# Attention in two halves with the experts between them, and the gathers moved into the second half

## The diff under test

The attention block becomes a function that is called twice, for batches 0 to 3 ahead of the experts and for batches 4 to 7 behind them. In the first half two scatters are issued per step in place of one. In the second half two gathers are issued per step, and the work of the fourth block is done by VectorE (`combine`, `finish`) and ScalarE (tanh in place of silu: silu(y) = 0.5 y (1 + tanh(y/2))) within the steps; only the last two tiles are finished behind it. The fourth block's loop is gone. The second norm no longer makes a second normalised and turned copy of x: the mean of xn is nearly zero, so it is a factor per token (`again`), which cancels in q and k but for the small constant (`eps_q`, `eps_k`) and is multiplied into v; `g_norm` is applied when the batch is taken from `xn_t`.

```diff
+                then(nc.vector.reciprocal(var_back[:, :], var_eps[:, :]))
+                then(nc.vector.tensor_tensor(var_norm[:, :], meanvar[:, :, 1], var_back[:, :], ALU.mult))
+                nc.vector.tensor_scalar(var_again[:, :], var_norm[:, :], EPS, None, ALU.add).then_inc(var_ready, 1)
...
-                moments(range(TILES))
...
-                normed(xa_rows, range(TILES), xa_ready)
...
-                            src = xa_rows[:, at, c * P:(c + 1) * P]
-                            last = nc.tensor.transpose(ps_xn[i][:, c, t * P:(t + 1) * P], src, ident[:, :])
...
-                        last = nc.scalar.activation(xa_t[:, c, of_batch(b, N)], ps_xn[i][:, c, :], ACT.Copy, scale=g_col[:, c:c + 1])
...
+        def attend(tag, B0, gathers, x_back=None, result=None):
...
+            def steps(eng, step):
+                for b in range(B0, B0 + 2):
+                    for hp in range(HP):
+                        step(b, hp)
+                with eng.Fori(B0 + 2, B0 + NB_A) as b:
+                    for hp in range(HP):
+                        step(b, hp)
+                for hp in range(LATE):
+                    step(B0 + NB_A, hp)
...
+            def finish(dve, tile, i, count):
+                dst = result[:, i, :]
+                nc.vector.scalar_tensor_tensor(dst, shared_y[:, tile, :], 0.5, attn_out[:, tile, :], ALU.mult, ALU.mult).then_inc(finish_step, 1)
+                dve.wait_ge(finish_step, count)
+                nc.vector.tensor_tensor(dst, dst, x_back[:, tile, :], ALU.add).then_inc(finished, 1)
...
@@ ScalarE, second half
+                        if gathers and hp % 2 == 0 and live(b, hp, 4):
+                            act.wait_ge(sum_step, TOPK * (TOPK * (b - B0) + hp // 2 - 1))
+                            nc.scalar.activation(tanh[:, i, :], total[:, i, :], ACT.Tanh, scale=0.5).then_inc(tanh_done, 1)
...
@@ VectorE, second half, in each step ahead of q_norm
+                    def combine(dve, b, hp):
+                        i, half = (hp // 2) % 2, hp % 2
+                        at = TOPK * (b - B0) + hp // 2
+                        if half == 0 and started(b):
+                            nc.vector.tensor_copy(gate_now[:, i:i + 1, :], gates[:, tile_at(b, hp, 0), :])
+                            nc.vector.tensor_copy(slot_now[:, i:i + 1, :], slots[:, tile_at(b, hp, 0), :]).then_inc(slots_now, 1)
+                        if half == 1 and live(b, hp, 5):
+                            dve.wait_ge(tanh_done, at - 1)
+                            nc.vector.scalar_tensor_tensor(shared_y[:, tile_at(b, hp, 2), :], tanh[:, i, :], 1.0, total[:, i, :], ALU.add, ALU.mult).then_inc(gate_kept, 1)
+                        if live(b, hp, 2):
+                            j = 1 - i
+                            dve.wait_ge(picked_in[j][half], 32 * (2 * (b - B0) + (hp // 2 + 1) // 2))
+                            for k in range(2 * half, 2 * half + 2):
+                                base = shared_y[:, tile_at(b, hp, 1), :] if k == 0 else total[:, j, :]
+                                nc.vector.scalar_tensor_tensor(total[:, j, :], picks[:, j, k, :], gate_now[:, j, k:k + 1], base, ALU.mult, ALU.add).then_inc(sum_step, 1)
+                        if half == 1 and live(b, hp, 9):
+                            dve.wait_ge(out_normed, b)
+                            finish(dve, tile_at(b, hp, 4), i, at - 3)
...
@@ VectorE, both halves
+                            for c in range(KC):
+                                last = nc.vector.scalar_tensor_tensor(xs_lo[:, c, :], xn_t[:, c, batch_cols(b)], g_col[:, c:c + 1], xs_hi[:, c, :].bitcast(F32), ALU.mult, ALU.subtract)
+                            nc.vector.tensor_tensor(kv_rows[:, :, DH:2 * DH], ps_kv[:, :, DH:2 * DH], bcast(again[:, batch_tiles(b)].unsqueeze(2), [P, TT, DH]), ALU.mult).then_inc(v_scaled, 1)
...
@@ GpSimd, behind q_scale of each step
-                        nc.gpsimd.indirect_dma_start(slot_x, bass.IndirectOffsetOnAxis(slot_stage[:, i, k:k + 1], 0), row_stage[:, i, :], None)
+                            for k in range(2 * (hp % 2), 2 * (hp % 2) + 2):
+                                if gathers:
+                                    nc.gpsimd.indirect_dma_start(picks[:, i, k, :], None, slot_y, bass.IndirectOffsetOnAxis(slot_now[:, i, k:k + 1], 0)).then_inc(picked_in[i][hp % 2], 16)
+                                else:
+                                    nc.gpsimd.indirect_dma_start(slot_x, bass.IndirectOffsetOnAxis(slot_stage[:, i, k:k + 1], 0), row_stage[:, i, :], None).then_inc(rows_sent[i], 16)
```

More of the change, by code:

```diff
@@ L567, in build @@
-        QT = 2 * TT
[L568 to L603, removed]
+        sh_loaded = [sem(f"sh_loaded{k}") for k in range(3)]
+        rows_sent = [sem(f"rows_sent{i}") for i in range(2)]
+        x_again = sem("x_again")
+        out_stored = [sem(f"out_stored{i}") for i in range(2)]
+        NB_A = B // 2
@@ L605, in build @@
+        shared_y = x_sb
+        QT = 2 * TT
+        pick_f = sbuf(attention, "pick_f", [P, QT, QT])
+        pick_row = sbuf(attention, "pick_row", [P, QT, QT], F32R)
         pick_set = sem("pick_set")
@@ L648, in build @@
         out_normed = sem("out_normed")
-        sh_loaded = [sem(f"sh_loaded{k}") for k in range(3)]
+        v_scaled = sem("v_scaled")
         rows_staged = sem("rows_staged")
[L651 to L711, removed]
@@ L795, in step @@
-                    if live(b, hp, 1):
-                        pe.wait_ge(qnorm_ready, u)
-                        if hp == 1 and started(b):
-                            pe.wait_ge(kt_hi_ready, b + 1)
-                            pe.wait_ge(kt_lo_ready, b + 1)
-                        elif live(b, hp, 2):
-                            pe.wait_ge(qt_hi_ready, u - 1)
-                            pe.wait_ge(qt_lo_ready, u - 1)
-                        for h in range(2):
-                            for t in range(TT):
-                                last = nc.tensor.transpose(ps_t[:, h * N + t * P:h * N + (t + 1) * P], q_norm[:, t, h, :], ident[:, :])
-                        last.then_inc(q_turned, 1)
@@ L808, in step @@
-                    if hp == 0 and started(b):
-                        pe.wait_ge(xs_hi_ready, b + 1)
-                        pe.wait_ge(xs_ready, b + 1)
-                        if not first(b):
-                            pe.wait_ge(rec_ready, u - 2)
-                        for t in range(TT):
-                            for c in range(KC):
-                                cols = slice(t * P, (t + 1) * P)
-                                last = mm3(ps_kv[:, t, :], xs_hi[:, c, cols], xs_lo[:, c, cols],
-                                           wkv_hi[:, c, :], wkv_lo[:, c, :], c == 0, c == KC - 1)
-                        last.then_inc(kv_done, 1)
@@ L820, in step @@
-                    if started(b):
+                            if hp == 2:
+                                pe.wait_ge(kt_hi_ready, b + 1)
+                                pe.wait_ge(kt_lo_ready, b + 1)
+                            if live(b, hp, 3):
+                                pe.wait_ge(w_ready, u - 2)
+                            i = hp % 2
+                            for t in range(TT):
+                                cols = slice(t * P, (t + 1) * P)
+                                last = mm3(ps_s[:, t, :], kt_hi[:, cols], kt_lo[:, cols], qt_hi[:, i, :], qt_lo[:, i, :], True, True)
@@ new lines, in step @@
+                            last.then_inc(s_done, 1)
+                        if hp == 1 and started(b):
+                            pe.wait_ge(knorm_ready, b + 1)
+                            if not first(b):
+                                pe.wait_ge(qt_lo_ready, u - 1)
+                                pe.wait_ge(qt_hi_ready, u - 1)
+                            for t in range(TT):
+                                last = nc.tensor.transpose(ps_t[:, t * P:(t + 1) * P], k_norm[:, t, :], ident[:, :])
+                            last.then_inc(k_turned, 1)
@@ new lines, in step @@
+                        if live(b, hp, 3):
+                            if live(b, hp, 4):
+                                pe.wait_ge(rec_ready, u - 3)
+                            elif hp == 3:
+                                pe.wait_ge(pick_set, 2)
+                            if hp == 1 and started(b):
+                                pe.wait_ge(kv_copied, b + 1)
+                                pe.wait_ge(v_scaled, b + 1)
+                            pe.wait_ge(pair_hi_ready, u - 2)
+                            pe.wait_ge(pair_lo_ready, u - 2)
+                            for c in range(QT):
+                                for w in (pair_hi, pair_lo):
+                                    last = nc.tensor.matmul(sum_rows, pick_row[:, c, :], w[:, c * P:(c + 1) * P],
+                                                            start=(c == 0 and w is pair_hi), stop=(c == QT - 1 and w is pair_lo))
+                            last.then_inc(sums_done, 1)
```

(159 more changed lines are left out.)

674 lines of the change are left out of this document (310 added, 364 removed).

## What the kernel has to compute

```python
x  = L0_attn_x                        # (8, 256, 256)
xn = _layernorm(x)
# attention
xa = _layernorm(xn) * g_norm
q, k, v = heads(xa @ Wq), xa @ Wkv[:, :128], xa @ Wkv[:, 128:]
q, k = 4 * l2norm(16 * q), 4 * l2norm(k)
out = softmax(q @ k.T) @ v
s = _layernorm(out.reshape(B, N, 2048) @ Wout) * g_out
# experts
logits = xn @ Wr.T + 0.5 * dom        # dom: a small net on the mean of xn over tokens
idx, w = top4(logits + router_bias), normalised softmax scores
y = sum_k w[k] * ((silu(xn @ Wg[idx[k]]) * (xn @ Wu[idx[k]])) @ Wd[idx[k]])
y = y + sum_i (silu(xn @ Sg[i]) * (xn @ Su[i])) @ Sd[i]
return x + s * silu(y)
```

## Where the time went without the edit

| | us |
|---|---|
| median of 3 runs | 914.53 |
| the profiled execution, its time | 918.38 |
| its span in the profile | 916.5 |
| TensorE (PE) busy | 707.7 (77%) |
| VectorE (DVE) busy | 671.3 (73%) |
| ScalarE (ACT) busy | 455.5 (50%) |
| GpSimd (POOL) busy | 440.2 (48%) |

### One profiled run, no edit

How to read it: one execution, slowest core, us unless ns; L and a number is a source line. 1 busy time by engine, 2 the same in 40 slices (tenths; PEclk the granted TensorE clock), 3 DMA queues, 4 the chain that set the end, 5 groups by cost and what they waited for, 6 DMA issues and landing times. The chain is left out here.

```text
span 916.5 us, 17008 instructions
## 1 busy us (share of the span) xinstructions
PE 707.7 (77%) x5058; PEld 635.7 (69%) x5058; DVE 671.3 (73%) x1203; ACT 455.5 (50%) x1128; POOL 440.2 (48%) x378
## 2 busy tenths in 40 slices
PE   2721279999999999999999998597999999980000
PEld 2710258888898888888888887487999999970000
DVE  6699748889798898988989888363666666654665
ACT  2640057777677777767777776332333333420000
POOL 1264467677776777767767676100000000007775
PEclk9965589999999999999999999798999999995555
DMA  9990002121112211211112112477888888863443
GB/s 305 379 341 24 23 29 59 54 61 56 52 58 55 60 52 56 61 56 52 57 52 63 52 58 57 163 229 240 263 271 271 270 268 267 271 203 109 121 122 107
DMA packets 97643, 122.49 MB, mean 134 GB/s; under 512 B 9681, under 2 KB 84690, under 8 KB 97362
## 3 DMA queue, kind: packets, MB, share of 16 engines
q1 hardware_dynamic: 71938, 87.97, 31.1%
q0 software_dynamic: 6144, 16.79, 5.8%
q10 hardware_dynamic: 19536, 17.44, 5.7%
HBM read 77.99 MB, written 44.17 MB: 133 GB/s over the span
## 5 line engine op out<-in xcount | busy, mean ns | idle before, releaser
L1017 POOL TENSOR_TENSOR pair_lo<-pair_f,pair_hi 128x512 fp32r<-128x512 f32 x64 | 86.1, 1346 | 74.3 <-ACT pair_hi L903 74.3
L1318 DVE TENSOR_TENSOR he<-ps_gu,gate_e 64x256 f32<-64x256 f32 x128 | 54.6, 427 | 86.6 <-ACT gate_e L1267 85.8
L1381 POOL TENSOR_TENSOR pace<-minus_half 128x1 f32<-128x1 f32 x12 | 2.8, 232 | 238.3 <-DVE slot_now L1396 238.1
L874 ACT ACTIVATE w_f<-ps_s 128x1024 f32<-128x1024 f32 x64 | 65.7, 1026 | 95.5 <-PE ps_s L742 95.5
L973 DVE TENSOR_TENSOR w_lo<-w_f,w_hi 128x1024 fp32r<-128x1024 f32 x64 | 98.6, 1541 | 2.0 <-ACT w_hi L882 1.4
L1014 POOL TENSOR_TENSOR pair_f<-w_f 128x512 f32<-128x512 f32 x64 | 83.2, 1301 | 4.3 <-ACT w_f L874 2.3
L1031 POOL TENSOR_TENSOR q_scale<-q_var,minus_half 128x4 f32<-128x4 f32 x64 | 69.0, 1078 | 31.0 <-DVE q_var L988 29.5
L953 DVE TENSOR_TENSOR q_norm<-ps_q,q_scale 128x512 f32<-128x512 f32 x64 | 44.3, 692 | 47.1 <-POOL q_scale L1031 46.6
L740 PE MATMUL ps_q<-wq_hi,xs_hi 128*128 128x256 f32 x256 | 77.9, 304 | 0.0
L980 DVE TENSOR_TENSOR ot_lo<-ot_f,ot_hi 128x512 fp32r<-128x512 f32 x64 | 76.7, 1199 | 1.4 <-ACT ot_hi L897 1.4
L844 PE MATMUL ps_acc<-wo_hi,ot_hi 128*128 128x256 f32 x256 | 72.2, 282 | 3.2 <-DVE ot_lo L980 3.2
(11 more groups left out here) (212 smaller groups left out, 2276.4 us busy)
## 6 DMA issues: line engine op xcount, KB each, us to landing
we<-w_expert SPq DMA_DIRECT2D x128, 192.0 KB, 3.0
slot_x<-zeros SPq DMA_DIRECT2D x16, 1024.0 KB, 10.8
rec_b<-rec_line SPq DMA_DIRECT2D x64, 256.0 KB, 3.2
x_in<-slot_x SPq DMA_DIRECT2D x64, 256.0 KB, 3.6
slot_y<-y_out ACTq DMA_DIRECT2D x64, 256.0 KB, 3.6
x_sb<-x SPq DMA_DIRECT2D x8, 256.0 KB, 5.8
attn_out<-wq SPq DMA_DIRECT2D x1, 2048.0 KB, 13.6
wo_raw<-wout SPq DMA_DIRECT2D x1, 2048.0 KB, 19.1
```

The lines of the kernel that those rows point to most:

```text
L1017: nc.gpsimd.tensor_tensor(pair_lo[:, :], pair_f[:, :], pair_hi[:, :].bitcast(F32), ALU.subtract).then_inc(pair_lo_ready, 1)
```

## Forecast, written ahead of the run

The prediction took VectorE to replace TensorE as the bound in attention's second half, at some 8.1 us per step. It summed 914.5 - 85 - 8 + 25 + 32 + 3 = 881.5, predicting 882 us, 8 in 10 between 860 and 904.

## On the chip

The kernel now needs 4.0% more time.

The changed kernel takes 951.32 us (median of 4 runs, 946.84 to 953.75), the kernel before 913.94 in the same session: ratio 1.0401, 95% interval 1.0358 to 1.0444. It is 4% slower, where 4% faster was forecast.

The account below looks back on a forecast made before the run.

Parts of the forecast that it names:

- The closing stretch without TensorE goes, a second fill and drain of the attention comes: Behind the experts, moving gathers and sums into attention saves about 85 us; attention's second fill, drain and barrier cost about 25 us.
- A second transfer per step is mostly hidden, 3 us: On GpSimd in attention, a second 1 us indirect transfer per step mostly hides in the 1.2 us pair_hi wait; costs 3 us.
- VectorE bounds the second half at 8.1 us, 32 us: In the second attention half, added sums and products make VectorE the bound instead of TensorE: 1.0 us more for 32 steps.
- The forecast's way to a slower kernel: Combining between q_var and q_norm on VectorE delays TensorE: steps reach 9.3 us, time 921 us; chance of slower 0.08.
- The preparation gives 8 us: Before attention, VectorE loses 48 of 172 instructions, about 15 us, half perhaps covering other waits: 8 us off.

## Review

### Why the prediction was wrong

The main cause: the second indirect transfer per step, put behind q_scale on GpSimd, is still running when VectorE begins w_lo (the low part of the softmax weights, a subtraction of two 128x1024 tiles in SBUF), and is then held until 0.8 to 1.3 us behind w_lo's end: up to 3.1 us in place of 1.0. Behind it GpSimd's next operation comes late (pair_f, a sum over the same weights), then ScalarE, which needs pair_f before it squares q, then the next q_scale; so the attention's step goes from 7.04 to 8.66 us in the first half. With that second scatter left out, the step was 7.01 us. With all scatters in place but w_lo replaced by an equally long operation with one operand from SBUF, none was held and the step was 7.26. With the first transfer of each step moved ahead of q_scale and nothing left out, no transfer was held in either half, and the kernel took 905.23 us in place of 951.32: 1% less than the kernel before, not 4% more.

**The closing stretch without TensorE goes, a second fill and drain of the attention comes: right in sum.** 85 us off and 25 on were forecast, 60 net. What lies outside the steps and the preparation gave back about 64 us of the span; the two parts were not measured apart.

**A second transfer per step is mostly hidden, 3 us: this step failed.** The forecast set the transfer's 1 us against the 1.2 us per step that GpSimd waited, before, for ScalarE's pair_hi (the high part of pair_f). The room was there: with w_lo replaced by an equally long operation that does not collide, the step was only 0.22 us longer than before, 7 us in all. What it missed is that a change of place on GpSimd shifts which of its instructions runs beside which of VectorE's. The first half lost 52 us, 3 of them foreseen. The trace of before had a sign of it. GpSimd's pair_f took 1287 to 1311 ns in all 64 steps, while w_lo, which started after it (by 0.8 us in the step at 303 us), took 1541 ns on average, against 1.20 us where it is not held. In every step it ended about 1.1 us behind pair_f's end: w_lo waited for pair_f, and VectorE, busy 6.1 us of the 7.04 of a step, had room for that. After the change it is the second scatter that runs when w_lo starts, and GpSimd that waits; the median of w_lo falls from 1603 to 1200 ns. One step of before (start, length), then w_lo before and in the first half after (shortest, median, longest in ns):

```profile
302.66 1.31 POOL L1014 TENSOR_TENSOR pair_f<-w_f 128x512 f32<-128x512 f32 x1
303.44 1.62 DVE L973 TENSOR_TENSOR w_lo<-w_f,w_hi 128x1024 fp32r<-128x1024 f32 x1
```

```profile
L973 DVE TENSOR_TENSOR w_lo<-w_f,w_hi x64: 1202/1603/1996, 126.9 to 569.6; 128x1024 fp32r<-128x1024 f32 x64
L1040 DVE TENSOR_TENSOR a_w_lo<-a_w_f,a_w_hi x32: 1148/1200/2331, 124.9 to 396.6; 128x1024 fp32r<-128x1024 f32 x32
```

**VectorE bounds the second half at 8.1 us, 32 us: right in itself.** With the gathers left out, VectorE's sums and products made the step 8.17 us, 36 us over the 32 steps, with VectorE busy 93% of it. With the gathers the step is 8.53, 48 us: the gathers are held there as well (9 of 64 over 1.7 us), and alone, with the sums left out, they cost more than the sums, 8.68 us per step. The forecast's way to a slower kernel, the combining in the loop of the one q buffer at 9.3 us per step, did not come.

**The preparation gives 8 us: this failed too, nothing of it shows.** The first step starts at 116.7 us, before at 116.4. VectorE's second normalisation (16 operations, 5.25 us) did go, but it had filled a wait for the small matmuls of the net on the mean of xn. In VectorE's timeline (start, length) before:

```profile
35.74 5.25 DVE L430 TENSOR_SCALAR parts<-x_sb,meanvar,rstd 128x256 f32<-128x256 f32 x16
41.56 0.19 DVE L458 TENSOR_TENSOR task<-ps_small,b_b 128x32 f32<-128x32 f32 x1 [0.56 <-PE ps_small L377]
```

After:

```profile
36.47 1.22 DVE L427 TENSOR_REDUCE x_sum<-xn_t 128x4 f32<-128x1024 f32 x1 [3.69 <-ACT xn_t L278]
41.92 0.19 DVE L435 TENSOR_TENSOR task<-ps_small,b_b 128x32 f32<-128x32 f32 x1 [4.24 <-PE ps_small L366]
```

The operation behind it (on `task`) starts at 41.9 us instead of 41.6. Its wait for TensorE, 0.56 us even behind the 5.25 us, said that VectorE was not what ended last there; a share of the instructions in a stretch said nothing of that.

In sum: forecast 32 + 3 - 8 - 60 = -33 us; the traces give 36 (sums) + 12 (gathers on top) + 52 (scatters) + 0 - 64 = +36 us.

### What to carry to other kernels

Before adding an instruction to GpSimd's list, look in the timeline at what VectorE runs at that place, above all at operations with two operands from SBUF, and try the new one elsewhere; here the same transfers in another place were worth 46 us. An operation whose mean is well above the length it has alone (w_lo, 1541 against 1200 ns) may already be held by the other engine, and a shift of some tenths of a microsecond can turn round which of the two loses: with a power of 1.05 us in the second scatter's place, GpSimd was held in 11 of 32 steps and w_lo in 15 others. An engine's idle share tells what fits in sum, but in a loop through three engines only the order of the list tells what the added work costs.

### What the runs showed of the hardware

In these runs VectorE's w_lo, which reads two operands from SBUF, and GpSimd's operations exclude each other, and it is not the transfer's traffic: a power over 128x4 that takes 1.05 us alone took up to 3.33 us in the scatter's place. With a reduction of the same length (1.20 us) that reads one operand in w_lo's place, none of 64 scatters took over 1.21 us. The Trainium skill, "SBUF — State Buffer", section "Who interferes with whom", says that a VectorE instruction with two SBUF inputs contends with a GpSimd instruction that reads SBUF, and that the order of issue decides which of the two blocks; the pair w_lo and pair_f of the kernel before (1541 ns and 1.30 us) agrees, and so does the run with the reduction. One thing differs from it: by the trace most of the long second scatters began half a microsecond ahead of w_lo and were held all the same (that of 2.97 us at 308.42, w_lo at 308.94).

When a held operation is let go, the trace does not show, only when it ends. Of the 22 long scatters 8 ended 0.83 or 0.84 us behind w_lo's end, and 14 ended 1.25 or 1.26 us behind it, among them the one at 308.42 us; in all of these 14 VectorE's qt_lo began as w_lo ended. The held powers ended 0.92 to 0.93 or 1.32 to 1.33 us behind w_lo's end. Why there are two lengths, the runs leave open.

The preparation shows what looks like the same exclusion, in both kernels: a VectorE operation over 128x32 took 6.93 us, and it ended together with GpSimd's subtraction over 128x4096 beside it (45.94 + 6.93 = 52.87 and 43.98 + 8.84 = 52.82 us); no run took it apart. After, on each engine:

```profile
45.94 6.93 DVE L441 SCALAR_TENSOR_TENSOR task<-task,task_s 128x32 f32<-128x32 f32 x1
```

```profile
43.98 8.84 POOL L315 TENSOR_TENSOR wq_lo<-attn_out,wq_hi 128x4096 fp32r<-128x4096 f32 x1 [17.59 <-ACT wkv_hi L293]
```
